# Group 1's down products in three passes, and ScalarE in the normalisation of the head

**Profile.** How to read it: one execution, slowest core, us unless ns; L and a number is a source line. 1 busy time by engine, 2 the same in 40 slices (tenths; PEclk the granted TensorE clock), 3 DMA queues, 4 the chain that set the end, 5 groups by cost and what they waited for, 6 DMA issues and landing times.

```text
span 112.9 us, 1518 instructions; the slowest of 8 cores (112.1 to 112.9 us)
## 1 busy us (share of the span) xinstructions
PE 109.0 (96%) x457; PEld 81.9 (73%) x457; DVE 83.9 (74%) x175; ACT 72.3 (64%) x126; POOL 82.7 (73%) x89
## 2 busy tenths in 40 slices
PE   5999999999999999999999999999999999999990
PEld 2368778476657678888888788888888878888890
DVE  0689994999545549685993996999496696676971
ACT  4049999375245799699659694685685835553700
POOL 4337799999763397995968999779999976544400
DMA  3998992002681865996997799897954900000002
GB/s 83 187 300 239 332 316 76 0 0 58 226 261 28 144 124 150 202 187 147 231 206 242 155 185 213 187 184 207 198 112 54 207 17 0 0 0 0 0 0 93
DMA packets 4039, 15.68 MB, mean 139 GB/s; under 512 B 448, under 2 KB 1216, under 8 KB 4032
## 3 DMA queue, kind: packets, MB, share of 16 engines
q0 software_dynamic: 2016, 11.01, 44.4%
q1 hardware_dynamic: 2016, 4.58, 14.2%
HBM read 15.33 MB, written 0.26 MB: 138 GB/s over the span
## 4 chain that ended last, share of the span: by engine, by line
PE 96%; DVE 1%; issue 0%
PE p_u L999 9%; PE p_u L997 9%; PE p_u L998 9%; PE p_g L997 8%; PE p_g L999 8%; PE p_g L998 8%; PE p_y L1053 8%; PE p_y L998 7%; PE p_y L997 7%; PE p_y L999 7%; PE p_y L977 4%; PE p_s L998 2%; PE p_s L999 2%; PE p_s L997 2%; PE p_s L1095 1%; PE p_u L989 1%
## 5 line engine op out<-in xcount | busy, mean ns | idle before, releaser
L519 POOL TENSOR_TENSOR hid_lo<-hid,hid_hi 128x512 fp32r<-128x512 f32 x22 | 31.2, 1447 | 11.7 <-ACT hid_hi L659 11.6
L647 ACT ACTIVATE p_g<-p_g 128x512 f32<-128x512 f32 x34 | 19.9, 585 | 23.7 <-PE p_g L999 23.6
L807 DVE TENSOR_TENSOR up_w<-p_u,weight_T 128x512 f32<-128x512 f32 x41 | 28.0, 682 | 9.3 <-PE p_u L999 7.7
L997 PE MATMUL p_u<-x_hi,w_hi 128*128 128x512 f32 x43 | 17.2, 399 | 0.0
L999 PE MATMUL p_u<-x_lo,w_hi 128*128 128x512 f32 x43 | 17.1, 397 | 0.0
L998 PE MATMUL p_u<-x_hi,w_lo 128*128 128x512 f32 x43 | 17.0, 395 | 0.0
L916 DVE TENSOR_TENSOR hid_lo<-p_g,hid_hi 128x512 fp32r<-128x512 f32 x13 | 9.0, 690 | 10.2 <-ACT hid_hi L659 10.2
L997 PE MATMUL p_g<-x_hi,w_hi 128*128 128x512 f32 x36 | 16.5, 458 | 0.0
L999 PE MATMUL p_g<-x_lo,w_hi 128*128 128x512 f32 x36 | 14.3, 397 | 0.0
L998 PE MATMUL p_g<-x_hi,w_lo 128*128 128x512 f32 x36 | 14.2, 394 | 0.0
L822 DVE TENSOR_TENSOR hid<-p_g,up_w 128x512 f32<-128x512 f32 x20 | 13.7, 687 | 0.6
(11 more groups left out here) (185 smaller groups left out, 209.5 us busy)
## 6 DMA issues: line engine op xcount, KB each, us to landing
w_hi<-routed POOLq DMA_DIRECT2D x7, 768.0 KB, 7.0
w_lo<-routed POOLq DMA_DIRECT2D x7, 768.0 KB, 8.8
raw_w<-routed SPq DMA_DIRECT2D x3, 768.0 KB, 10.7
raw_w<-routed SPq DMA_DIRECT2D x3, 256.0 KB, 5.0
x_in<-x_tok SPq DMA_DIRECT2D x2, 128.0 KB, 2.9
raw_lru<-lru_mats SPq DMA_DIRECT2D x1, 256.0 KB, 9.0
x_res<-x_feat SPq DMA_DIRECT2D x1, 256.0 KB, 12.4
y_feat<-early_up SPq DMA_DIRECT2D x2, 128.0 KB, 2.0
```

Of the source, the lines that this page charges most:

```text
L519: pool.tensor_tensor(hid_parts[1][:, u % RING, :], hid[:, u % RING, :], hid_parts[0][:, u % RING, :].bitcast(F32), ALU.subtract).then_inc( ...
L647: act.activation(early_silus[u][0:rows(u), :] if u < EARLY else gate, gate, ACT.Silu).then_inc(silu_ready, 1)
L807: dve.tensor_tensor(up_w[:, u % UP_RING, :], banks[UP_BANK[u]][:, :], weight_T[:, :], ALU.mult).then_inc(up_ready, 1)
L997: pe.matmul(out_, w_hi, m_hi, start=start, stop=False)
```

**Timings so far.**

| What | Value |
|---|---|
| time, median of two runs | 121.76 us |
| the two runs | 114.89 and 128.64 us |
| the profiled execution | 115.03 us, span 112.9 us |
| granted TensorE clock, every core | 1.0 |
| busy: TensorE / VectorE / GpSimd / ScalarE | 109.0 / 83.9 / 82.7 / 72.3 us |

**Computes.**

```python
x = L0_attn_inputs
xn = _layernorm(x, axis=-1)
x = x + _L0_attn_ref(xn, ...) + _L0_ffn_ref(xn, ...)

# _L0_attn_ref
Bu = jnp.einsum('hd,btd->bth', B_norm, inputs_c)
h = diag_lambda * h + bu_t            # scanned over time
out = jnp.einsum('bth,dh->btd', hs, C_complex).real + inputs * D_skip

# _L0_ffn_ref: H = 128, I = 88, E = 64, top 8 of 4 of 8 groups, 2 shared
scores = jax.nn.sigmoid(x @ gate_w.T)
rw = ...                              # 2.5 * normalised scores of the chosen 8, else 0
def _mlp(x, gw, uw, dw):
    return jax.nn.silu(x @ gw.T) * (x @ uw.T) @ dw.T
expert_out = jax.vmap(lambda gw_, uw_, dw_: _mlp(x, gw_, uw_, dw_))(Wg, Wu, Wd)
out = jnp.einsum('eth,te->th', expert_out, rw) + _mlp(x, Sg, Su, Sd)
```

**Change tried.** The downs of group 1 (units 6 to 9) take three passes on high and low parts instead of one fp32 matmul; block 5 (the down weights of group 1) gets its parts, ScalarE casts the hidden values, and VectorE subtracts behind units 11 and 12. These downs, and the two drive products of the recurrence, move to other places of TensorE's stream. In the head, token blocks 1 and 3 are normalised by ScalarE in two steps, ScalarE copies the first half of `x_T`, the sigmoid comes ahead of the cast of block 0, VectorE's subtraction for block 0 comes inside the routing, and one dummy matmul stands where there were three. `carry` moves from unit 12 to unit 44 on VectorE.

```diff
-    DOWN_TRAIL = ((7, 7), (10, 6), (11, 5), (15, 4), (40, 5), (U, 4))
-    FULL_GROUPS = (0, 1)
+    DOWN_TRAIL = ((7, 7), (10, 6), (11, 5), (12, 6), (13, 7), (14, 5), (15, 4), (40, 5), (U, 4))
+    FULL_GROUPS = (0,)
...
-        SLOT_OF = {9: 7, 10: 8, 8: 9, 11: 10}
+        SLOT_OF = {9: 7, 10: 8, 5: 9, 8: 10, 11: 11}
         HIGH_SLOT = {5: 4, 9: 5} | {GU * i - 12: i for i in SUMMED_GROUPS[2:]}
-        NEGATE_SLOT = {11: 4} | {GU * i - 6: i for i in SUMMED_GROUPS[1:]}
+        NEGATE_SLOT = {12: 4} | {GU * i - 6: i for i in SUMMED_GROUPS[1:]}
         LOW_SLOT = {10: 4} | {GU * i - 7: i for i in SUMMED_GROUPS[1:]}
         LATER_BLOCKS = sorted(SLOT_OF, key=SLOT_OF.get)
         BLOCK_ORDER = HEAD_BLOCKS + LATER_BLOCKS
         DVE_LO = [u for u in SPLIT if u >= FOUR_GATES and u % 2 == 0 and u not in (28, 30)]
-        POOL_LO = [u for u in SPLIT[:-1] if u not in DVE_LO]
+        DVE_EARLY_LO = [SC + GU + k for k in range(GU)]
+        POOL_LO = [u for u in SPLIT[:-1] if u not in DVE_LO + DVE_EARLY_LO]
...
+            elif u in DVE_EARLY_LO:
+                eng.wait_ge(early_lo_ready, DVE_EARLY_LO.index(u) + 1)
...
-            pool.wait_ge(norm_ready, SUB)
+            pool.wait_ge(even_norm_ready, 2)
...
-            between = {9: gamma, 15: clamp, 18: re_cos, 20: im_sin, 22: im_cos, 23: re_sin, 24: in_re, 26: in_im,
+            between = {10: gamma, 15: clamp, 18: re_cos, 20: im_sin, 22: im_cos, 23: re_sin, 24: in_re, 26: in_im,
...
-
-                act.wait_ge(x_T_ready, h + 1)
+                act.wait_ge(x_loaded[h], 16)
+                act.wait_ge(minus_mean_ready, h + 1)
+                act.activation(centred[:, h, :], x_in[:, 2 * h + 1, :], ACT.Identity,
+                               bias=minus_mean[:, 2 * h + 1:2 * h + 2]).then_inc(centred_ready, 1)
+                act.wait_ge(rstd_ready, h + 1)
+                act.wait_ge(centred_ready, h + 1)
+                act.activation(x_norm[:, 2 * h + 1, :], centred[:, h, :], ACT.Copy,
+                               scale=rstd[:, 2 * h + 1:2 * h + 2]).then_inc(odd_norm_ready, 1)
+            act.wait_ge(x_turned, 1)
+            act.copy(x_T[:, half(0)], p_x[0][:, 0:HALF_T]).then_inc(first_x_T_ready, 1)
+            for h in range(2):
+                if h == 1:
+                    act.wait_ge(second_x_T_ready, 1)
                 act.copy(x_hi[:, half(h)], p_x[h][:, 0:HALF_T]).then_inc(x_hi_ready, 1)
                 if h == 0:
                     act.wait_ge(small_loaded, 16)
                     act.copy(shared[0][:, :], raw_shared).then_inc(shared_hi_ready, 1)
-            block_hi(0)
             act.wait_ge(logits_ready, 1)
             act.activation(scores, p_s[:, 0:SUB * E], ACT.Sigmoid).then_inc(scores_ready, 1)
+            block_hi(0)
...
-                after(act, rates_step, RATES, "powers")
+                after(act, rates_step, RATES, "exponents")
...
+                after(act, rates_step, RATES, "powers")
...
-            recurrence = {6: weight_out, 11: angle, 13: turns, 14: whole_turns, 23: decay_table, 18: sine, 19: cosine,
+            recurrence = {6: weight_out, 8: angle, 9: turns, 10: whole_turns, 23: decay_table, 18: sine, 19: cosine,
                           20: drive_tables, 37: state_hi_re, 40: state_hi_im}
-            DRIVE_OUT_SLOTS = [11, 13]
+            DRIVE_OUT_SLOTS = [11, 14]
...
+                dve.tensor_scalar(minus_mean[:, subs(h)], mv[:, subs(h), 0], -1.0, None, ALU.mult).then_inc(
+                    minus_mean_ready, 1)
             dve.wait_ge(x_loaded[0], 16)
             for s in range(SUB // 2 - 1):
                 statistics(s)
             statistics(SUB // 2 - 1).then_inc(stats_ready, 1)
             means(0)
+            variances(0)
             dve.wait_ge(x_loaded[1], 16)
-            statistics(SUB // 2)
-            variances(0)
-            for s in range(SUB // 2 + 1, SUB):
+            for s in range(SUB // 2, SUB):
                 last = statistics(s)
             last.then_inc(stats_ready, 1)
             means(1)
             variances(1)
-            for s in range(SUB):
-                if s % (SUB // 2) == 0:
-                    dve.wait_ge(rstd_ready, s // (SUB // 2) + 1)
+            for h in range(2):
+                s = 2 * h
+                dve.wait_ge(rstd_ready, h + 1)
                 dve.tensor_scalar(x_norm[:, s, :], x_in[:, s, :], mv[:, s, 0:1], rstd[:, s:s + 1],
-                                  ALU.subtract, ALU.mult).then_inc(norm_ready, 1)
-            for h in range(2):
-
-                dve.wait_ge(x_turned, h + 1)
-                dve.tensor_copy(x_T[:, half(h)], p_x[h][:, 0:HALF_T]).then_inc(x_T_ready, 1)
+                                  ALU.subtract, ALU.mult).then_inc(even_norm_ready, 1)
+            dve.wait_ge(x_turned, 2)
+            dve.tensor_copy(x_T[:, half(1)], p_x[1][:, 0:HALF_T]).then_inc(second_x_T_ready, 1)
             for h in range(2):
                 dve.wait_ge(x_hi_ready, h + 1)
                 dve.tensor_tensor(x_lo[:, half(h)], p_x[h][:, 0:HALF_T], x_hi[:, half(h)].bitcast(F32),
                                   ALU.subtract).then_inc(x_lo_ready, 1)
-
-            wait_block_hi(dve, 0)
-            dve.tensor_tensor(block_part(0, 1), raw_block(0), block_part(0, 0).bitcast(F32),
-                              ALU.subtract).then_inc(first_lo_ready, 1)
...
+            wait_block_hi(dve, 0)
+            dve.tensor_tensor(block_part(0, 1), raw_block(0), block_part(0, 0).bitcast(F32),
+                              ALU.subtract).then_inc(first_lo_ready, 1)
...
+            def early_lo(u):
+                wait_hi(dve, u)
+                dve.tensor_tensor(hid_parts[1][:, u % RING, :], hid_place(u), hid_parts[0][:, u % RING, :].bitcast(F32),
+                                  ALU.subtract).then_inc(early_lo_ready, 1)
+
...
+                dve.wait_ge(first_x_T_ready, 1)
                 dve.wait_ge(res_loaded, 16)
                 dve.scalar_tensor_tensor(carried, x_T[:, :], col_in(D_SKIP), x_res[:, :],
                                          ALU.mult, ALU.add).then_inc(carried_ready, 1)
-            recurrence = {12: [(carry,)], 15: [(turned, "less_a")], 16: [(turned, "less_b")],
+            recurrence = {44: [(carry,)], 12: [(turned, "less_a"), (turned, "less_b")],
...
+                for v in {11: DVE_EARLY_LO[:3], 12: DVE_EARLY_LO[3:]}.get(u, []):
+                    early_lo(v)
...
-                pe.wait_ge(norm_ready, s + 1)
+                pe.wait_ge((even_norm_ready, odd_norm_ready)[s % 2], s // 2 + 1)
                 h, c = divmod(s, SUB // 2)
                 last = pe.transpose(p_x[h][:, c * P:(c + 1) * P], x_norm[:, s, :], ident[:, :])
                 if c == SUB // 2 - 1:
                     last.then_inc(x_turned, 1)
-            warm(3)
+            warm(1)
...
-                pe.wait_ge(x_T_ready, h + 1)
+                pe.wait_ge((first_x_T_ready, second_x_T_ready)[h], 1)
...
-            DRIVE_BEHIND = [6, 8]
+            DRIVE_UNITS = [11, 13]
...
-                    if v in DRIVE_BEHIND:
-                        drive(DRIVE_BEHIND.index(v))
+                if u in DRIVE_UNITS:
+                    drive(DRIVE_UNITS.index(u))
```

More of the change, by code:

```diff
@@ L103, in build @@
         x_norm = sb("x_norm", [P, SUB, D])
+        centred = sb("centred", [P, 2, D])
         x_res = sb("x_res", [P, T])
@@ L126, in build @@
         mv = sb("mv", [P, SUB, 2])
-        var_eps, rstd, minus_half = (sb(s, [P, SUB]) for s in ("var_eps", "rstd", "minus_half"))
+        var_eps, rstd, minus_half, minus_mean = (
+            sb(s, [P, SUB]) for s in ("var_eps", "rstd", "minus_half", "minus_mean"))
         sums = sb("sums", [P, SUB])
@@ L207, in build @@
             sem(s) for s in ("consts_ready", "ident_ready", "zeros_ready", "filled"))
[L208 to L211, removed]
+        stats_ready, mean_ready, var_eps_ready, minus_mean_ready, rstd_ready = (
+            sem(f"{s}_ready") for s in ("stats", "mean", "var_eps", "minus_mean", "rstd"))
+        centred_ready, even_norm_ready, odd_norm_ready = (
+            sem(f"{s}_ready") for s in ("centred", "even_norm", "odd_norm"))
+        x_turned, first_x_T_ready, second_x_T_ready, x_hi_ready, x_lo_ready = (
+            sem(s) for s in ("x_turned", "first_x_T_ready", "second_x_T_ready", "x_hi_ready", "x_lo_ready"))
         logits_ready, scores_ready, weight_turned, weight_T_ready = (
@@ L224, in build @@
         w_hi_ready = sem("w_hi_ready")
-        first_lo_ready, w_lo_ready, lo_dve = sem("first_lo_ready"), sem("w_lo_ready"), sem("lo_dve")
+        first_lo_ready, w_lo_ready, lo_dve, early_lo_ready = (
+            sem(s) for s in ("first_lo_ready", "w_lo_ready", "lo_dve", "early_lo_ready"))
         early_ready, pre_ready = sem("early_ready"), sem("pre_ready")
```

**After the run.** New time over old: 1.0032, so close to no change.

The changed kernel takes 115.36 us (median of 43 runs) against 114.98 us for the kernel before (median of 42 runs). The ratio is 1.0032, with a 95% interval of 1.0020 to 1.0045: 0.3% slower. Before and after, some runs on a chip come out over 126 us with one half of the cores at a lower clock, which is why the two runs of before lay so far apart; they are left out of the ratio.

What follows compares the result with a forecast made beforehand. The prediction took TensorE's stream, 96% of the chain that ended last, to bound the kernel. From 115.03 us it took off 0.66 us for the downs and 0.15 us for the head: 114.2 us, range 113.5 to 115.2.

Steps and rivals of the forecast that it cites:

- Each split down saves 0.17 us: Group 1's downs on TensorE: 0.70 us split against 0.87 us full; four units give 0.66 us.
- The head gives 0.15 us: Head: first products some 0.35 us earlier, but unit 4's gate waits for ScalarE's copy, so only 0.15 us gained.
- ScalarE's chain through the table load: Head: ScalarE's unbroken work from first cast to unit 1's copy, ending at 13.54 us, would move only 0.15 us.
- The feeders have room: 30 to 40 us: ScalarE and VectorE about half idle, so four casts and four subtractions fit; GpSimd is closest.
- GpSimd's low part of block 8 comes 0.7 us before down 10 needs it: Ahead of down 10: GpSimd's low part of block 8 would be ready about 0.7 us before TensorE needs it.
- strongest way to the slow side: GpSimd's chain from negation to block 8 runs late, stalling TensorE before down 10; three 1.3 us waits give about 118 us.
- `carry` stays within the slack of the tail: Tail: the moved `carry` of 0.74 us on VectorE stays just within the slack of the last low parts.

Runs made afterwards that it cites:

- the head part alone: Kernel before with only the head's normalisation, copies, cast order and low part of block 0 changed: 115.2 us median, ratio to before 1.0014 (0.9981 to 1.0047).
- the group 1 part alone: Kernel before with group 1's split downs and the moved drives, angle tables and `carry`, head as before: ratio to before 0.9995 (0.9968 to 1.0023).

**Why the prediction was wrong.**

The prediction was 114.2 us, 0.7% below 115.03 us, in a range of 113.5 to 115.2 us; measured were 115.36 us, 0.3% slower than before. It is within 2%, as forecast, but on the other side and just outside the range.

**The main cause.** The change makes TensorE wait for parts that other engines now finish too late. On the slowest core of its profile the new waits are 0.26 us (low pass of block 0, the gate weights of group 0), 0.12 us (unit 4's gate), 0.43 us (turn of the routing weights), 0.31 us (down 10, which needs the parts of block 8) and 0.49 us (near 55 us, where group 6's weights come late), 1.61 us in sum; four passes that were late or behind a wait were stretched by 0.08 to 0.11 us each, another 0.40 us. Against these 2.0 us stand 0.7 us that the four split downs save and an estimated 0.5 us from a shorter pitch of all matmuls (their distance from start to start). From the first shared product to the last matmul TensorE took 109.91 - 8.43 = 101.48 us before and 110.59 - 8.30 = 102.29 us after: 0.8 us more. On the five cores without the wait near 55 us it took 101.7 us, so about 0.25 us more. All but the 0.12 us at unit 4 come from two sources, and either one can be taken away alone. With the low part of block 0 put back ahead of the routing (and its cast ahead of the sigmoid) the kernel was 0.36% faster than before (interval of the ratio 0.9939 to 0.9989); with block 8's parts made one unit earlier, at their old unit, it was 0.42% faster (0.9927 to 0.9989); with both it took 115.51 us where the kernel before took 117.03 us on the same chip, another one.

**Each split down saves 0.17 us.** Right: 0.69 us from start to start against 0.87 us, and 0.7 us for the four.

**The head gives 0.15 us.** Wrong, and the step that failed most. The forecast rightly saw that ScalarE's chain through the table load, not the first product, sets unit 4, but sized that chain wrongly: it ends later, not earlier. ScalarE's copy of unit 1, which frees unit 4's bank, starts at 12.64 to 13.35 us over the cores after, against 12.27 to 12.96 us before, since the sigmoid waits for the logits (0.34 us on the slowest core) and the cast of block 0 now stands behind it. And the forecast's sum held no term at all for the subtraction that moves into the routing. There VectorE runs it in 1.71 us, from 10.14 us, beside a subtraction of GpSimd that started at 10.02 us; at its old place it took 0.84 us in the kernel before. Block 0's low pass waits for it, and the routing, 1.5 us longer, makes the turn of the weights wait. In place of 0.15 us off, the first shared product started 0.13 us earlier (8.30 against 8.43 us), and the three waits behind it cost 0.26 + 0.12 + 0.43 = 0.81 us.

**The feeders have room; GpSimd's low part of block 8 comes 0.7 us before down 10 needs it.** Wrong by 1.0 us: it came 0.3 us late. ScalarE's negation of group 4 began at 34.52 us, behind a copy, a Silu and two casts; GpSimd waited for it with its next issue until 36.32 us, then needed 1.76 us for unit 10, where such a subtraction takes 1.29 us at 41.27 us, and had block 8 at 38.85 + 1.29 = 40.14 us; down 10 started at 40.20 us. The prediction had named this chain as its strongest way to the slow side, with the right links. It also said that the next groups' weights would be late with it, and that is the part that sets the slowest core: the load of group 6 is issued at 43.75 us, not at 42.18 us, and on three of eight cores TensorE stands for up to 0.6 us near 55 us. The head has a share in that: counted from the first shared product, the load was issued at 33.7 us before, 34.5 us with the head part alone, 34.6 us or later with the group 1 part alone, and 35.4 us with both. Since the time is that of the slowest core, a wait that strikes some cores counts in full.

**`carry` stays within the slack of the tail.** Right: on no core does TensorE's stream have a gap behind 57 us.

**Not foreseen: the pitch.** Each pass starts 0.2322 us behind the one before it, no longer 0.2333 us, and in the stretch from 30 to 40 us 0.230 us, no longer 0.234 us. The kernel before with two of the change's buffers declared and left unused ran at the same pitch, 144 passes in 33.43 us and not 33.60 us; it was traced on another chip, so that a difference between the chips is not excluded. Without the shorter pitch the changed kernel would be slower still, by an estimated 0.5 us: that the forecast missed by no more than it did is in part luck. The unused buffers alone brought no gain in time that is clear of noise (ratio to before 0.998, interval 0.9946 to 1.0014).

**What to carry to other kernels.**

Where one engine sets the pace, price each moved instruction of its feeders at the new place: beside what does it run there, and what stands behind it in the same queue. An idle share of an engine is no room if the work is put behind a wait; a repair that gained 0.7% over the changed kernel here was to make a part in the pause ahead of that wait. And where the slowest core counts, a load with little slack is a cost even if most cores never feel it.

**What the runs showed of the hardware that was not expected.**

A subtraction of VectorE with both inputs in SBUF, 128x512 fp32, took 0.69 us where no subtraction of GpSimd ran beside it and 1.71 us when one had started 0.12 us ahead of it: it ended at 11.85 us, 0.54 us behind the end of GpSimd's at 11.31 us. It was 1.70 to 1.72 us on all eight cores of each of the three kernels that have it inside the routing. The other way round, a subtraction of GpSimd that took 1.29 us at 41.27 us took 1.76 us at 37.12 us, where VectorE was in a subtraction of the same kind from 37.04 us. The Trainium skill, "SBUF — State Buffer", section "Who interferes with whom", says: "A DVE instruction with two SBUF inputs contends with a GpSimd instruction that reads SBUF". These rows agree.

The pitch of the split matmuls went with the buffers that a kernel declares: 144 passes took 33.60 us before and, on another chip, 33.43 us with 260 unused values for each partition declared among the buffers. On every core of the six traced kernels with these buffers the pitch between 58 and 75 us was 0.232 us, and on every core of the two without them 0.233 us. A comparison of the two on one chip with nothing else changed was not made; which address does it, and why, was not tried.
